# A post-norm decoder layer on eight cores: where the second half of self-attention's scores is issued

## The chip, the cores and the metric

One Trainium2 chip, eight cores. Each core computes one batch element of eight with the same program and the same weights; no data passes between cores. The metric is device time in microseconds (us) of the slowest core.

## The reference

All in float32, for each batch element with T = 128 rows and D = 512 columns:

```python
x = layernorm(x + self_attention(x))          # 32 heads of 16, 8 key/value heads, rotary, causal
x = layernorm(x + cross_attention(x, context))  # 32 heads of 128, 4 key/value heads, 256 keys
x = layernorm(x + experts(x))                 # base 512x512 + 8 rank-16 experts, top 2
```

The change lies in self-attention alone:

```python
q, k = rope(x @ Wq), rope(x @ Wk); v = x @ Wv
scores = where(causal, q @ k.T / 4, min)      # per head, 128 x 128
ctx = softmax(scores) @ v
out = ctx @ Wo
```

## The kernel before, in words

The program is written engine by engine. Each engine runs its own list in the order in which it stands; semaphores tie the lists together, and nothing reorders them. So the order of calls in the block of TensorE, and in the block of VectorE, is the schedule.

**Self-attention** is worked in eight waves, one for each key/value head, with four query heads (4 x 128 columns) in a wave. The scores of a wave fill one bank of PSUM, `SC[w % 4]`, banks 2 to 5. A wave goes through these steps:

- `masked(w)` on TensorE writes the causal mask into the bank (one bf16 matmul of 512 columns). For waves 4 to 7 it waits until the exponentials of wave w - 4 are done, since the bank is theirs.
- `scores(half, slots)` on TensorE adds the scores. The contraction has 32 rows, so wave r of a half uses the rows 32 r to 32 r + 31 of the array (a row group), and up to four waves stand beside each other in it. `half` 0 holds waves 0 to 3, `half` 1 waves 4 to 7.
- `negated_maximum(w)` on VectorE (DVE), then `exponentials(w)` on ScalarE (ACT), four instructions of 128 columns.
- `transpose_probs(w)` on TensorE, four transposes into bank 6 (even waves) or bank 0 (odd waves). It waits for the exponentials of wave w and for the copy of wave w - 2 out of the same bank.
- `probs_copy(w)`, on DVE for waves 1, 3, 5 and on ACT for the others. `exponentials(g)` waits for the transposes of wave g - 2, as `probs` has two buffers.

Two waves make a chunk c. `weigh_values(c)` on TensorE makes the row sums (`onepad`) and the weighted values (`vpad`) with 32 small matmuls once both copies of the chunk are there; `attn_normalized(c)` on DVE is a reciprocal of 128 columns and a product; `project_out(c)` on TensorE multiplies with the output weights. The layer norm follows the last of them.

On ACT the order is exponentials 0, 1, copy 0, exponentials 2, 3, copy 2, exponentials 4, 5, copy 4, exponentials 6, 7, copies 6, 7. It is the same before and after.

**Cross-attention** streams 18 blocks of weights of 1 MB. Each float32 weight is split into a high part (made by ACT, `weights_high`; for the first two blocks by GpSimd, POOL) and a low part (made by POOL, L347), and each product takes three matmuls (L382). Behind self-attention ACT begins with `weights_high(4)`, which POOL waits for.

In the rows below, L373 is the helper of every transpose, L445 is `masked`, L456 is `scores`, L476 is `weigh_values`, L503 is `project_out`, L973 is `negated_maximum`, L759 is `exponentials`, L981 and L983 are `attn_normalized`, L967 is a copy on DVE and L725 one on ACT. A float32 matmul stands as two records, so `scores` of four waves are x16, `scores` of two are x8.

Of the kernel before, what the change touches and what calls it, by code (L numbers as in the profile page):

```python
# [34 lines left out]
NS = KV  # L35
# [42 lines left out]
def decoder(nc, x, xt_in, context, sa_wq, sa_wkv, sa_wo, stream, lora, base_b, table, out):  # L78
    with ExitStack() as ctx:
# [136 lines left out]
        def PT(w):  # L216

            return bank[6] if w % 2 == 0 else bank[0]

        def SUM(c):  # L220

            return (bank[1] if c < C - 1 else bank[3])[:, 0:T]

        def AT(c):

            return bank[1][:, T:2 * T] if c < 2 else bank[2][:, 0:T] if c == 2 else bank[5][:, 0:T]
# [4 lines left out]
        def PT_COPIED(w):  # L231

            if w in DVE_WAVES:
                return pt_copied_dve, DVE_WAVES.index(w) + 1
            return pt_copied, ACT_WAVES.index(w) + 1

        def chunked(ap):
            return ap[:, :].rearrange("p (c n) -> p c n", c=C)
# [131 lines left out]
        def _(pe):  # L370
            def transpose_blocks(dst, srcs):
                for j, s in enumerate(srcs):
                    last = pe.transpose(dst[:, j * P:(j + 1) * P], s, ident[:])  # L373
                return last
# [65 lines left out]
            def masked(waves):  # L440

                for w in waves:
                    if w >= NS // 2:
                        pe.wait_ge(exp_done, w - NS // 2 + 1)
                    pe.matmul(SC[w % (NS // 2)][:], identb[:], maskb[:].unsqueeze(1).to_broadcast([P, GS, T]),  # L445
                              start=True, stop=False, skip_group_check=True)

            def scores(half, slots):


                pe.wait_ge(kt_copied, 1)
                pe.wait_ge(qt_copied, half + 1)
                for j in range(2):
                    for r in slots:
                        rows = slice(r * QUAD, (r + 1) * QUAD)
                        mm = pe.matmul(SC[r][:, 2 * j * T:2 * (j + 1) * T], qt[rows, 2 * half + j, :], kt[rows, half, :],  # L456
                                       start=False, stop=(j == 1), skip_group_check=True)
                        if j == 1:
                            mm.then_inc(s_ready, 1)

            def transpose_probs(w):
                pe.wait_ge(exp_done, w + 1)
                if w == 0:

                    pe.wait_ge(qt_copied, 1)
                elif w >= 2:
                    pe.wait_ge(*PT_COPIED(w - 2))
                transpose_blocks(PT(w), [probs[:, w % 2, j, :] for j in range(GS)]).then_inc(pt_ready, 1)

            def by_quadrant(o, c, stationary):  # L470


                for e in range(2):
                    for quad in range(4):
                        w, i = 2 * c + quad // 2, 2 * (quad % 2) + e
                        mm = pe.matmul(o[quad * QUAD:(quad + 1) * QUAD, 0:T], stationary(w, (1 - e) * HD),  # L476
                                       pt[:, w % 4, i, :], start=(e == 0), stop=(e == 1), skip_group_check=True)
                return mm

            def weigh_values(c):  # L480

                for w in (2 * c, 2 * c + 1):
                    pe.wait_ge(*PT_COPIED(w))
                if c == 0:

                    pe.wait_ge(qt_copied, 2)
                    pe.wait_ge(made, 11)
                elif c < C - 1:
                    pe.wait_ge(at_copied, c)
                if c == 2:  # L490

                    pe.wait_ge(exp_done, 5)
                if c == C - 1:

                    pe.wait_ge(exp_done, NS)
                by_quadrant(SUM(c), c, lambda w, o: onepad[:, o:o + QUAD]).then_inc(sum_ready, 1)
                by_quadrant(AT(c), c, lambda w, o: vpad[:, w, o:o + QUAD]).then_inc(at_ready, 1)

            def project_out(c):
                pe.wait_ge(at_copied, c + 1)  # L500
                if c == 0:
                    pe.wait_ge(wo_in, 16)
                mm = pe.matmul(WO_ACC[:], attn_t[:, c, :], wo[:, c, :], start=False, stop=(c == C - 1),  # L503
                               skip_group_check=True)
                if c == C - 1:
                    mm.then_inc(proj_ready, 1)
# [124 lines left out]
            transpose_q(1)  # L631
            transpose_probs(1)
            masked((4, 5))
            scores(1, (0, 1))
            transpose_probs(2)
            weigh_values(0)
            transpose_probs(3)
            masked((6, 7))
            scores(1, (2, 3))
            transpose_probs(4)  # L640
            weigh_values(1)
            transpose_probs(5)
            project_out(0)
            transpose_probs(6)
            transpose_probs(7)
            weigh_values(2)
# [270 lines left out]
        def _(dve):  # L917
            chain = [0]

            def link(ins):  # L920

                chain[0] += 1
                ins.then_inc(dve_chain, 1)
                dve.wait_ge(dve_chain, chain[0])
# [37 lines left out]
            def probs_copy(g):  # L962
                dve.wait_ge(pt_ready, g + 1)
                if g >= 4:

                    dve.wait_ge(at_ready, g // 2 - 1)
                dve.tensor_copy(pt[:, g % 4], chunked(PT(g))).then_inc(pt_copied_dve, 1)  # L967

            def negated_maximum(g):
                dve.wait_ge(s_ready, g + 1)  # L970
                if g >= len(SC):
                    dve.wait_ge(exp_done, g - len(SC) + 1)
                dve.tensor_reduce(smax[:, g % len(SC), :], chunked(SC[g % len(SC)]), AX_X, ALU.max, negate=True)\  # L973
                    .then_inc(max_set, 1)

            def attn_normalized(c):
                dve.wait_ge(sum_ready, c + 1)
                if c < 2:

                    dve.wait_ge(at_ready, c + 1)  # L980
                link(dve.reciprocal(share_of[:, c % 2, :], SUM(c)))  # L981
                dve.wait_ge(at_ready, c + 1)
                dve.tensor_tensor(attn_t[:, c, :], AT(c), share_of[:, c % 2, :], ALU.mult).then_inc(at_copied, 1)  # L983
# [108 lines left out]
            queries_scaled(1)  # L1092
            negated_maximum(3)
            probs_copy(1)
            negated_maximum(4)
            negated_maximum(5)
            attn_normalized(0)
            probs_copy(3)
            negated_maximum(6)
            negated_maximum(7)  # L1100
# [113 lines left out]
```

## Time and profile before

| | us |
|---|---|
| median of 3 runs | 144.76 |
| lowest and highest of them | 143.06, 146.98 |
| time of the profiled execution | 145.48 |
| its span on core 0, the slowest | 143.7 |
| spans of the other seven cores | 139.0 to 140.4 |
| granted TensorE clock, mean: core 0, and the others | 0.969, and 0.994 to 0.998 |

The span runs from the first to the last instruction of a core; the time of the execution is 1.78 us longer than the span of its slowest core. The granted clock is a share of full speed, 2.4 GHz; 0.50 is 1.2 GHz. On core 0, TensorE is busy for 133.3 us of the span, POOL for 106.3, ACT for 94.0 and DVE for 86.2. One execution of each kernel is profiled, on all cores.

### The profile page before, as it was taken

The numbers are of one execution on the slowest core, as the hardware profiler recorded it, in microseconds if no ns is written. First come the engines' busy times: TensorE is split into PE (matmuls) and PEld (weight loads), VectorE is DVE, ScalarE is ACT, GpSimd is POOL, SyncE is SP. The second block draws the span as 40 slices with busy tenths as digits, with TensorE's granted clock in tenths as the row PEclk, the third lists the DMA queues.
The fourth block names the chain that finished last, engine by engine and source line by source line (L and its number), as shares of the span: only waits on it lengthen the run. The fifth ranks groups of instructions, "written<-read, shape, count | busy, mean of one in ns | idle before, by whom it ended". The sixth has DMA issues, their size and how long they took to land.

```text
span 143.7 us, 2478 instructions; the slowest of 8 cores (139.0 to 143.7 us)
## 1 busy us (share of the span) xinstructions
PE 133.3 (93%) x838; PEld 104.9 (73%) x838; DVE 86.2 (60%) x203; ACT 94.0 (65%) x228; POOL 106.3 (74%) x109
## 2 busy tenths in 40 slices
PE   7798599999999999999999999999999999899950
PEld 2386257665888888898998899889988888655730
DVE  0023854756732155978667776686678688727742
ACT  4002664589579699999788887987895534414351
POOL 6006999914998889999999999999999999200000
PEclk9999965999999999999999999999999999999997
DMA  4799999946074483675585567559642000000002
GB/s 104 186 359 308 279 324 349 358 139 237 5 239 144 201 276 66 246 228 151 205 290 155 180 255 235 160 196 287 185 158 113 0 0 0 0 0 5 0 0 73
DMA packets 4770, 24.06 MB, mean 167 GB/s; under 512 B 659, under 2 KB 915, under 8 KB 2326
## 3 DMA queue, kind: packets, MB, share of 16 engines
q1 hardware_dynamic: 4614, 23.77, 51.3%
q8 instruction: 7, 0.11, 0.3%
q10 hardware_dynamic: 144, 0.13, 0.3%
q14 instruction: 5, 0.04, 0.1%
HBM read 23.64 MB, written 0.26 MB: 166 GB/s over the span
## 4 chain that ended last, share of the span: by engine, by line
PE 77%; DVE 12%; DMA 5%; issue 2%; ACT 1%; SPq 1%; DVEq 0%
PE bank L382 53%; PE bank L373 12%; DMA wq<-in_wq 5%; PE bank L476 3%; PE bank L456 3%; PE bank L503 2%; PE bank L417 2%; DVE qrot L953 1%; DVE stats L990 1%; PE bank L445 1%; DVE smax L973 1%; DVE share_of L981 1%; DVE xol L927 1%; PE bank L708 1%; SPq L284 1%
## 5 line engine op out<-in xcount | busy, mean ns | idle before, releaser
L347 POOL TENSOR_TENSOR wl<-raw,wh 128x512 fp32r<-128x512 f32 x72 | 90.3, 1291 | 7.3 <-ACT wh L725 6.6
L725 ACT ACTIVATE wh<-raw 128x512 fp32r<-128x512 f32 x64 | 35.5, 631 | 0.0
L725 ACT ACTIVATE xpth<-bank 128x512 fp32r<-128x512 f32 x16 | 9.6, 600 | 14.1 <-PE bank L373 14.0
L382 PE MATMUL bank<-wh,xtl 128*128 128x512 f32 x40 | 17.0, 426 | 0.0
L382 PE MATMUL bank<-wh,xth 128*128 128x512 f32 x40 | 15.8, 394 | 0.0
L382 PE MATMUL bank<-wl,xth 128*128 128x512 f32 x40 | 15.7, 393 | 0.0
L1066 DVE TENSOR_SCALAR xp<-bank,xsum 128x256 f32<-128x256 f32 x32 | 14.0, 480 | 0.6
L812 ACT ACTIVATE bank<-bank,xmax 128x256 f32<-128x256 f32 x32 | 14.3, 447 | 0.0
L382 PE MATMUL bank<-wh,xol 128*128 128x512 f32 x32 | 13.0, 406 | 0.2
L1057 DVE TENSOR_REDUCE xmax<-bank 128x2 f32<-128x512 f32 x16 | 11.0, 686 | 3.7 <-PE bank L382 3.7
L1078 DVE CAST xoh<-bank 128x256 fp32r<-128x256 f32 x16 | 6.8, 422 | 10.3 <-PE bank L382 10.3
L927 DVE TENSOR_TENSOR xptl<-bank,xpth 128x512 fp32r<-128x512 f32 x16 | 11.0, 688 | 3.1 <-ACT xpth L725 3.0
L382 PE MATMUL bank<-wh,xoh 128*128 128x512 f32 x32 | 12.5, 391 | 0.0
L382 PE MATMUL bank<-wl,xoh 128*128 128x512 f32 x32 | 12.5, 391 | 0.0
L759 ACT ACTIVATE probs<-bank,smax 128x128 f32<-128x128 f32 x32 | 8.9, 378 | 3.6 <-DVE smax L973 2.3
L373 PE MATMUL bank<-ident,xp 128*128 128x128 f32 x64 | 9.7, 274 | 0.3 <-DVE xp L1066 0.3
L382 PE MATMUL bank<-kh,xql 128*128 128x256 f32 x32 | 9.5, 297 | 0.0
L382 PE MATMUL bank<-xpth,vl 128*128 128x256 f32 x32 | 9.2, 289 | 0.1
L382 PE MATMUL bank<-kh,xqh 128*128 128x256 f32 x32 | 9.1, 284 | 0.0
L382 PE MATMUL bank<-kl,xqh 128*128 128x256 f32 x32 | 9.0, 283 | 0.0
L382 PE MATMUL bank<-xpth,vh 128*128 128x256 f32 x32 | 9.0, 282 | 0.0
L382 PE MATMUL bank<-xptl,vh 128*128 128x256 f32 x32 | 9.0, 282 | 0.0
(152 smaller groups left out, 283.8 us busy)
## 6 DMA issues: line engine op xcount, KB each, us to landing
raw<-in_stream SPq DMA_DIRECT2D x18, 1024.0 KB, 5.3
wq<-in_wq SPq DMA_DIRECT2D x4, 256.0 KB, 6.7
raw<-in_stream SPq DMA_DIRECT2D x2, 512.0 KB, 9.3
wo<-in_wo SPq DMA_DIRECT2D x1, 1024.0 KB, 16.1
raw<-in_lora SPq DMA_DIRECT2D x1, 528.0 KB, 3.3
wkv<-in_wkv SPq DMA_DIRECT2D x2, 256.0 KB, 4.8
xt<-in_xt SPq DMA_DIRECT2D x1, 256.0 KB, 3.4
cx_raw<-in_context SPq DMA_DIRECT2D x1, 256.0 KB, 7.2
```

The source lines that it names most:

```text
L347: pool.tensor_tensor(piece(wl, n, j), piece(raw, n, j), piece(wh, n, j).bitcast(F32), ALU.subtract).then_inc(w_split, 1)
L373: last = pe.transpose(dst[:, j * P:(j + 1) * P], s, ident[:])
L382: mm = pe.matmul(o, l, r, start=(first and i == 0), stop=(last and i == len(ops) - 1), skip_group_check=True)
L456: mm = pe.matmul(SC[r][:, 2 * j * T:2 * (j + 1) * T], qt[rows, 2 * half + j, :], kt[rows, half, :], start=False, stop=(j == 1), skip_group ...
L476: mm = pe.matmul(o[quad * QUAD:(quad + 1) * QUAD, 0:T], stationary(w, (1 - e) * HD), pt[:, w % 4, i, :], start=(e == 0), stop=(e == 1), sk ...
L725: return act.activation(o, i, ACT.Copy, scale=scale)
L759: last = act.activation(probs[:, g % 2, i, :], SC[g % len(SC)][:, i * T:(i + 1) * T], ACT.Exp, bias=smax[:, g % len(SC), i:i + 1])
L812: last = act.activation(s, s, ACT.Exp, bias=xmax[:, u % 2, j:j + 1], accum_out=xsum[:, u % 2, 0, j:j + 1])
L927: return dve.tensor_tensor(o, whole, high.bitcast(F32), ALU.subtract)
L1057: dve.tensor_reduce(xmax[:, u % 2, :], XS[u % 2][:, :].rearrange("p (j k) -> p j k", j=2), AX_X, ALU.max, negate=True).then_inc(xmax_set, 1)
L1066: last = dve.tensor_scalar(xp[:, u % 2, j, :], XS[u % 2][:, j * KEYS:(j + 1) * KEYS], xsum[:, u % 2, 1, j:j + 1], None, ALU.mult)
L1078: link(dve.tensor_copy(xoh[:, u % 2], XO[:, 0:2 * T]))
```

## The change

On TensorE, the scores of waves 4 to 7 are no longer issued in two calls of two row groups (waves 4, 5 ahead of the transposes of wave 2, waves 6, 7 ahead of those of wave 4) but in one call of four row groups. It stands behind `masked((6, 7))`, and that behind `weigh_values(0)`. `weigh_values(1)` now stands ahead of the transposes of wave 4, and `project_out(0)` ahead of those of wave 5. On DVE, `attn_normalized(0)` moves ahead of the maxima of waves 4 and 5. No instruction is added or removed.

```diff
@@ TensorE
             transpose_probs(1)
             masked((4, 5))
-            scores(1, (0, 1))
             transpose_probs(2)
             weigh_values(0)
+            masked((6, 7))
+            scores(1, range(NS // 2))
             transpose_probs(3)
-            masked((6, 7))
-            scores(1, (2, 3))
+            weigh_values(1)
             transpose_probs(4)
-            weigh_values(1)
+            project_out(0)
             transpose_probs(5)
-            project_out(0)
             transpose_probs(6)
             transpose_probs(7)
             weigh_values(2)
@@ DVE
             probs_copy(1)
+            attn_normalized(0)
             negated_maximum(4)
             negated_maximum(5)
-            attn_normalized(0)
             probs_copy(3)
```

## Rows read from the trace of the kernel before

**Rows 1.** Cores of the execution: span, mean granted TensorE clock.

```profile
core 0: 143.7 us, clock 0.969
...
core 2: 140.4 us, clock 0.994
```

**Rows 2.** Core 1, one stretch: length, busy time (instructions) by engine, clock, DMA share, GB/s.

```profile
40.00:110.00 70.00, 70.00 (x428) 62.19 (x427) 47.52 (x101) 58.80 (x143) 68.79 (x55) 1.00 0.59 189
```

**Rows 3.** Core 1, TensorE in order of time: start, length, instructions [idle before].

```profile
12.38 1.15 PE L456 MATMUL bank<-kt,qt 32*128 32x256 f32 x16
...
15.44 0.66 PE L373 MATMUL bank<-ident,probs 128*128 128x128 f32 x4 [1.28 <-ACT probs L759]
...
17.07 0.59 PE L445 MATMUL bank<-maskb,identb 128*128 128x512 bf16 x2
17.59 1.13 PE L456 MATMUL bank<-kt,qt 32*128 32x256 f32 x8
18.66 0.66 PE L373 MATMUL bank<-ident,probs 128*128 128x128 f32 x4
19.24 0.64 PE L476 MATMUL bank<-pt,onepad 128*32 128x128 f32 x16
...
22.92 0.64 PE L476 MATMUL bank<-pt,onepad 128*32 128x128 f32 x16
...
23.93 0.66 PE L373 MATMUL bank<-ident,probs 128*128 128x128 f32 x4
24.42 1.02 PE L503 MATMUL bank<-wo,attn_t 128*128 128x512 f32 x2
...
26.16 0.63 PE L373 MATMUL bank<-ident,probs 128*128 128x128 f32 x4 [0.28 <-DVE pt L967]
```

**Rows 4.** Core 1, ScalarE in order of time.

```profile
14.24 2.17 ACT L759 ACTIVATE probs<-bank,smax 128x128 f32<-128x128 f32 x8 [2.00 <-DVE smax L973]
...
16.94 2.17 ACT L759 ACTIVATE probs<-bank,smax 128x128 f32<-128x128 f32 x8
19.35 0.60 ACT L725 ACTIVATE pt<-bank 128x512 f32<-128x512 f32 x1 [0.24 <-PE bank L373]
19.84 2.31 ACT L759 ACTIVATE probs<-bank,smax 128x128 f32<-128x128 f32 x8
23.03 0.60 ACT L725 ACTIVATE pt<-bank 128x512 f32<-128x512 f32 x1 [0.88 <-PE bank L373]
```

**Rows 5.** Core 1, VectorE in order of time.

```profile
13.52 1.29 DVE L973 TENSOR_REDUCE smax<-bank 128x4 f32<-128x512 f32 x2 [2.19 <-PE bank L456]
...
17.77 0.68 DVE L967 COPY pt<-bank 128x512 f32<-128x512 f32 x1
...
20.46 0.96 DVE L981 RECIPROCAL share_of<-bank 128x128 f32<-128x128 f32 x1 [0.41 <-PE bank L476]
...
21.66 0.68 DVE L967 COPY pt<-bank 128x512 f32<-128x512 f32 x1
...
25.34 0.68 DVE L967 COPY pt<-bank 128x512 f32<-128x512 f32 x1
```

**Rows 6.** Core 0, one stretch, with the columns of Rows 2.

```profile
20.00:22.00 2.00, 2.00 (x10) 1.17 (x9) 0.36 (x2) 0.67 (x3) 1.92 (x3) 0.50 1.00 360
```

**Rows 7.** Core 0, the chain that ended last, in order of time: start, length, what.

```profile
18.79 0.82 PE bank L445 x2
19.61 2.00 PE bank L456 x8
21.62 1.04 PE bank L373 x4
22.66 1.87 PE bank L476 x32
...
30.87 0.63 PE bank L373 x4
```

**Rows 8.** Core 0, waits of POOL: total us, times, longest.

```profile
POOL wl L347 <- ACT wh L725: 6.6, 3, 5.0
```

## The prediction

> **What bounds the kernel now.** I read the spans of the cores first: core 0 stands alone at 143.7 us with a clock of 0.969, the next slowest, core 2, ends at 140.4 [rows 1]. Then the busy times by stretch: behind self-attention TensorE is busy for 70.00 of 70 us [rows 2], and the waits show POOL with time to spare (on core 0 it waited 6.6 us for ScalarE, and TensorE never for it) [rows 8]. ACT, and through it POOL, starts that part when the copies of self-attention are done, so what self-attention loses or wins should move everything behind it by the same amount. The question is when the last transposes (wave 7) start: 26.16 on core 1 [rows 3]. For this I take core 1, whose clock stays full, and read its three engines side by side; core 0 shows what a low clock adds.
>
> From 17.07 to 26.16 TensorE on core 1 is nearly closed: each piece starts as the one before it lets go, with only a 0.28 us wait, for a copy on DVE, at the end [rows 3]. ScalarE has some air: it waits 0.24 and 0.88 us for transposes ahead of its copies of waves 2 and 4 [rows 4]. So TensorE is the bound of this stretch by a small margin, and the chain scores, maximum, exponentials, transposes, copy runs just beside it.
>
> **What is removed.** Two calls of scores with eight records take 1.07 us each from start to next start (17.59 to 18.66); one with sixteen takes 1.15 us [rows 3]. So TensorE's work falls by about 1.07 us. The masks, transposes and sums are the same in number.
>
> **What is moved, worked out on core 1.** Pitches from start to next start: masks of two waves 0.52 (17.07 to 17.59), transposes 0.58 ahead of weighing (18.66 to 19.24) and 0.49 otherwise (23.93 to 24.42), weighing 1.01 (22.92 to 23.93) [rows 3]. Hand-offs: exponentials to transposes 1.20 from the start of a wave (14.24 to 15.44), transposes to a copy on ACT 0.69 (18.66 to 19.35), that copy to the next exponentials 0.49 (19.35 to 19.84), scores to maximum 1.14 for four row groups (12.38 to 13.52), weighing to the reciprocal 1.22 (19.24 to 20.46), reciprocal to the next instruction of DVE 1.20 (20.46 to 21.66), end of a copy on DVE to TensorE 0.14 (26.02 to 26.16) [rows 3 to 5]. One wave's exponentials take 1.08 (a half of 2.17), two maxima 1.29 with 0.61 for the first [rows 4, 5].
>
> Up to the masks of waves 4 and 5, done at 17.59, nothing changes. Then:
> - Transposes of wave 2: its exponentials start at 16.94, so they can start at 18.14. TensorE waits 0.55 us that the scores used to fill.
> - Weighing 0 at 18.72 (the copy of wave 1 ends at 18.45 [rows 5]); masks of 6 and 7 at 19.73. They wait for the exponentials of wave 3, done at about 19.2: no stall. I cost this new wait at nothing; its cover is weighing 0 with 0.5 us to spare.
> - Scores of four waves at 20.25, the first maximum at 21.4. Before, exponentials 4 had started at 19.84; now they start when that maximum is out, 0.65 to 0.7 us later, at 22.1. That is **2.3 us later**, though ACT has been free since about 19.7.
> - attn_normalized(0) ahead of the maxima: it can start at 18.72 + 1.22 = 19.94 and ends at 21.15, before the scores are there. It costs nothing; left behind the maxima it would have pushed the copy of wave 3.
> - The copy of wave 3 stands behind the maxima of 4 and 5, so it runs from 22.65 to 23.3. Weighing 1 waits for it and starts at 23.45, and TensorE has been idle since the transposes of wave 3 (20.25 + 1.08 + 0.5 = 21.8): about 1.6 us. Queued behind this wait are the transposes of wave 4, which could have started at 23.3.
> - Transposes of wave 4 at 23.45 + 1.01 = 24.45, copy of wave 4 at 25.15 (ACT has waited 0.8 us, since 24.35), exponentials 6 at 25.65, 7 at 26.73. project_out(0) and the transposes of wave 5 (25.8) fit in between, and exponentials 7 find their buffer free at 26.5.
> - Transposes of wave 6 at 26.85, of wave 7 at 26.73 + 1.20 = 27.93.
>
> Before it was 26.16, so an undisturbed core loses **1.77 us**. The split of it: exponentials 4 start 2.3 later, and half a microsecond comes back since the old order ended on DVE's copy of wave 5 (0.28) and on TensorE, not on exponentials 7. The freed 1.07 us of TensorE turns into idle time. What follows (weighing 2 and 3, project_out, layer norm, cross-attention) is untouched and shifts with it. No DMA is moved and no queue of SP or POOL is passed; POOL starts its low parts later but had the 6.6 us on core 0 without harm [rows 8].
>
> The trace shows ScalarE and DVE as the slower hands: a wave needs 1.08 us of exponentials and about 0.65 of a maximum, while all four waves' scores are out of TensorE in 1.14 [rows 3 to 5]. The Trainium skill, page TensorEngine Tiling (Array Packing), section PSUM Bottleneck, says the same as a rule: "Tiling speeds up TensorE but not PSUM evacuation". By it, packing the scores denser wins nothing once their readers set the pace.
>
> **The clock.** On core 0 it stands at 0.50, that is at 1.2 GHz, in the midst of this stretch [rows 6]. TensorE's pieces then took 0.8 to 0.9 for the masks, 2.00 for eight scores records, 1.04 for transposes, 1.87 for weighing [rows 7], and from the masks to the transposes of wave 7 core 0 needed 12.1 us (18.79 to 30.87) where core 1 needed 9.1 (17.07 to 26.16): about 3.1 us more [rows 3, 7]. After the change, with the same dip, the chain to the first maximum is transposes 1.04, weighing 1.87, masks 0.9 and scores 2.1 = 5.9 instead of 3.28: 2.6 more. Four row groups at the low clock aren't in the trace: between 1.15 (no slower) and 4.0 (two times 2.00); I take 2.1, since eight records also took 2.00 low against 1.07 full, and four groups cost what two do. So a core with the dip loses 1.77 + 2.6 - 3.1 = **1.3 us**.
>
> **The sum.** Profiled execution: 145.48, with core 0 dipped as slowest, gives 146.8; without a dip on any core, core 2's 140.4 + 1.77 + the 1.78 outside the span = 144.0. The median of the runs shown is 0.7 below the profiled time. 144.76 + 1.3 = 146.1 for a dipped slowest core, 144.76 + 1.77 = 146.5 for one whose clock stays. I say 146.3, up 1.1%.
>
> **Rivals.**
> - *The clock suffers more* (0.27). What preceded the dip on core 0 was idle time (1.28 us ahead of the first transposes, as on all cores, and another wait soon after). The new order adds 0.55 us of idle time right behind it and 1.6 us later, and the cores that kept the clock in this execution were close to the same pattern. Price: if the slowest core of the middle run had no dip and now has one, 1.77 + 2.6 = 4.4; if the dip only lasts on through weighing 1 and the transposes of wave 4, 1.3 + 0.9 + 0.5 = 2.7. That is 147.5 to 149.1; I say 148.2. Against it: seven of eight cores came through 1.28 us idle unharmed.
> - *TensorE stays the bound* (0.08), the other side: the 1.07 us come out and the time is 143.7. It decides if exponentials 4 may start later without the end noticing, that is by less than ScalarE's idle time, 0.24 + 0.88 = 1.12 us [rows 4]. For it: the old order is nearly closed on TensorE. Against it: I get 2.3 us, twice the allowance.
> - *The scores don't run four abreast* (0.04): behind the masks of 6 and 7 with DVE and ACT at other banks they take two times 1.07, 1.0 more on the path: 147.3. Against it: the first half's sixteen records in 1.15.
> - *No dip in the middle run* (0.11), where there was one in the runs before: 144.0.
> - The forecast as worked out has 0.50, with a range of its own from 145.2 to 147.4 (down to the four-group scores at 1.15 under a low clock; the 4.0 end would give 148.0 and is left to the range; and a third of a microsecond for each of the hand-offs taken from neighbours).
>
> **Range and chances.** 144.1 to 148.6: it leaves out the faster rival, half of the case without a dip and the worst of the clock. Within 2% (2.9 us) is what a measurement of this kernel can tell from no change. Slower by over that (above 147.66): most of the clock rival, a part of the narrow scores and of the forecast's upper end, 0.30. Faster by over it (below 141.87) needs more than all the idle time found here: 0.03. Same: 0.67.
>
> **What would show it.** In the trace after, on a core with full clock: sixteen records of scores in some 1.15 us, beginning 3.2 us behind the masks of 4 and 5 (it was 0.5); ScalarE idle for over 2 us ahead of exponentials 4 and waiting some 0.8 ahead of the copy of wave 4; TensorE idle for about 1.6 us ahead of weighing 1, released by DVE's copy of wave 3; the transposes of waves 6 and 7 released by ScalarE; the stretch from the masks to the transposes of wave 7 at 10.9 us instead of 9.1. I would be wrong if exponentials 4 began less than 1.2 us later than before, or if the part behind self-attention gave the loss back, which would show as TensorE waiting for less there, though it hardly waits at all.

## The result

Over 20 runs of each kernel the changed one takes 146.03 us in the median (144.48 to 160.64), the one before 145.86 (142.75 to 147.27). The ratio is 1.0118, with a 95% interval of 1.0065 to 1.0171: slower by 1.2%. It is more than the 0.1% between the two medians because it leaves out every run that is over 1.5% above the fastest of its own kernel, and that takes out 13 of the 20 runs of the kernel before and 3 of the 20 of the changed one.

The profiled execution took 146.00 us, with spans of 141.0 to 144.2. Core 1 of it, engine by engine, against [rows 3 to 5]. TensorE, start and length in us:

```profile
18.10 0.59 PE L445 MATMUL bank<-maskb,identb 128*128 128x512 bf16 x2
19.13 0.66 PE L373 MATMUL bank<-ident,probs 128*128 128x128 f32 x4 [0.43 <-ACT probs L758]
...
20.73 0.61 PE L445 MATMUL bank<-maskb,identb 128*128 128x512 bf16 x2
21.26 1.15 PE L456 MATMUL bank<-kt,qt 32*128 32x256 f32 x16
22.34 0.65 PE L373 MATMUL bank<-ident,probs 128*128 128x128 f32 x4
24.41 0.64 PE L476 MATMUL bank<-pt,onepad 128*32 128x128 f32 x16 [1.42 <-issue]
...
25.43 0.66 PE L373 MATMUL bank<-ident,probs 128*128 128x128 f32 x4
...
27.80 0.66 PE L373 MATMUL bank<-ident,probs 128*128 128x128 f32 x4 [0.43 <-ACT probs L758]
28.84 0.66 PE L373 MATMUL bank<-ident,probs 128*128 128x128 f32 x4 [0.38 <-ACT probs L758]
...
33.59 0.80 PE L382 MATMUL bank<-wh,cxl 128*128 128x512 f32 x1
```

ScalarE of the same core:

```profile
17.87 2.24 ACT L758 ACTIVATE probs<-bank,smax 128x128 f32<-128x128 f32 x8
19.87 0.72 ACT L724 ACTIVATE pt<-bank 128x512 f32<-128x512 f32 x1
23.15 2.18 ACT L758 ACTIVATE probs<-bank,smax 128x128 f32<-128x128 f32 x8 [2.56 <-DVE smax L972]
26.12 0.60 ACT L724 ACTIVATE pt<-bank 128x512 f32<-128x512 f32 x1 [0.79 <-PE bank L373]
26.61 2.17 ACT L758 ACTIVATE probs<-bank,smax 128x128 f32<-128x128 f32 x8
```

VectorE of the same core:

```profile
20.93 0.96 DVE L980 RECIPROCAL share_of<-bank 128x128 f32<-128x128 f32 x1 [1.63 <-PE bank L476]
...
22.43 1.29 DVE L972 TENSOR_REDUCE smax<-bank 128x4 f32<-128x512 f32 x2 [0.21 <-PE bank L456]
23.63 0.68 DVE L966 COPY pt<-bank 128x512 f32<-128x512 f32 x1
```

Count each start from the masks at 18.10. Exponentials 4 start 5.05 us behind them, after ScalarE has stood idle for 2.56 us; before, they started 2.77 us behind them [rows 3, 4]. The idle 1.42 us ahead of weighing 1 stands as "issue", but the copy of wave 3 on DVE ends at 23.63 + 0.68 = 24.31 and weighing 1 starts 0.10 later: that is the releaser. The transposes of wave 4 wait behind it, and ScalarE's copy of wave 4 for them (0.79). The transposes of wave 7 start 10.74 us behind the masks instead of 9.09. TensorE is now idle four times in a stretch in which it had one wait of 0.28.

**A ruler.** From the start of the masks of waves 4 and 5 to the first matmul of cross-attention's keys (18.10 to 33.59) it is 15.47 to 15.53 us on all eight cores, and in the kernel before 13.81 to 13.82 on seven; the eighth, core 0 with its low clock, took 16.97. The change costs 1.69 us on a core with full clock, within 0.05, while the times of the kernel before scatter by 4.5 us. The experiments are read with this "stretch" first, and with the time second. A "dip" below is a time in which the granted clock stands at 0.50, that is at 1.2 GHz.

### The profile page after: what moved, and what is told of

Same layout as the page of the kernel before. It is cut to its first block, busy times and chain, and to the rows that moved or that the text cites. A ratio compares the mean times of both kernels' runs of the same rounds, so it can differ in the third digit from the quotient of the medians.

```text
span 144.2 us, 2477 instructions; the slowest of 8 cores (141.0 to 144.2 us)
## 1 busy us (share of the span) xinstructions
PE 130.6 (91%) x838; PEld 103.5 (72%) x838; DVE 85.7 (59%) x203; ACT 93.5 (65%) x228; POOL 106.4 (74%) x109
## 4 chain that ended last, share of the span: by engine, by line
PE 75%; DVE 8%; DMA 5%; ACT 5%; issue 3%; SPq 1%; ACTq 0%
PE bank L382 53%; PE bank L373 11%; DMA wq<-in_wq 5%; ACT probs L758 3%; PE bank L417 3%; PE bank L476 3%; PE bank L503 2%; PE bank L456 2%; DVE stats L989 1%; DVE xol L926 1%; PE bank L707 1%; SPq L284 1%; DVE xoh L1077 1%; DVE xptl L926 0%; DVE xmax L1056 0%
## 5 line engine op out<-in xcount | busy, mean ns | idle before, releaser
L724 ACT ACTIVATE xpth<-bank 128x512 fp32r<-128x512 f32 x16 | 9.6, 600 | 14.1 <-PE bank L373 14.1
```

The lines of the kernel that those rows point to most:

```text
L724: return act.activation(o, i, ACT.Copy, scale=scale)
```

## The experiments

All of them ran beside the kernel before; their ratios are to its times in the same session. "Stretch" is that of cores with full clock in it.

**The order behind the scores, undone in the changed kernel:**

```diff
             scores(1, range(NS // 2))
             transpose_probs(3)
-            weigh_values(1)
             transpose_probs(4)
-            project_out(0)
+            weigh_values(1)
             transpose_probs(5)
+            project_out(0)
```

> The changed kernel with TensorE's old order behind the scores: transposes of wave 4 ahead of weighing 1, those of wave 5 ahead of project_out(0). Theory: the transposes of wave 4 no longer stand behind weighing 1 (which waits for DVE's copy of wave 3), ScalarE's copy of wave 4 follows its exponentials with no wait of 0.8 us, so exponentials 6 start 0.8 us earlier (7.7 behind the masks instead of 8.5) and the stretch is 14.7 us. Half of the loss of 1.7 us is then this order's, half that of the late scores. Rival (the late scores alone cost it): unchanged, 15.5.

Stretch 14.79 to 14.84 us, exponentials 6 at 7.54 to 7.59 behind the masks; ratio of the times 0.9888 (0.9812 to 0.9964) to the kernel before. ScalarE on core 0:

```profile
22.41 2.18 ACT L758 ACTIVATE probs<-bank,smax 128x128 f32<-128x128 f32 x8 [2.56 <-DVE smax L972]
24.43 0.65 ACT L724 ACTIVATE pt<-bank 128x512 f32<-128x512 f32 x1
24.91 2.24 ACT L758 ACTIVATE probs<-bank,smax 128x128 f32<-128x128 f32 x8
```

The wait of 0.79 ahead of the copy is gone, that of 2.56 ahead of exponentials 4 stays. The rival falls: 0.7 of the 1.69 us are the price of weighing ahead of transposing.

**The same part alone, on the kernel before:**

```diff
             scores(1, (2, 3))
-            transpose_probs(4)
             weigh_values(1)
-            transpose_probs(5)
+            transpose_probs(4)
             project_out(0)
+            transpose_probs(5)
```

> The kernel before with one part of the change alone: weighing 1 ahead of the transposes of wave 4, project_out(0) ahead of those of wave 5; the scores stay in two pairs at their old places. Theory: exponentials 4 start as in the kernel before (2.8 us behind the masks), but ScalarE's copy of wave 4 waits a weighing longer (0.88 + about 1.0 us), so exponentials 6 start 1.0 later and the stretch is 14.6 us, +0.8. Rival (the order behind the scores is without effect, all of the loss is the late scores'): 13.8.

Stretch 14.54 to 14.55, +0.73 us; exponentials 4 at 2.77 as before, exponentials 6 at 7.57 instead of 6.45. ScalarE on core 1 shows where it goes: the wait ahead of the copy of wave 4 is 2.00 us, not 0.88 [rows 4].

```profile
20.54 2.31 ACT L759 ACTIVATE probs<-bank,smax 128x128 f32<-128x128 f32 x8
24.84 0.60 ACT L725 ACTIVATE pt<-bank 128x512 f32<-128x512 f32 x1 [2.00 <-PE bank L373]
```

The two experiments agree: 0.7 us for this part from either side, and 0.98 (14.80 less 13.82) for the late scores together with DVE's move.

**DVE's move undone in the changed kernel:**

```diff
             probs_copy(1)
-            attn_normalized(0)
             negated_maximum(4)
             negated_maximum(5)
+            attn_normalized(0)
             probs_copy(3)
```

> The changed kernel with attn_normalized(0) back behind the maxima of waves 4 and 5. Theory: in the new order of TensorE the move ahead is free (it runs while DVE waits for the scores) and it keeps the copy of wave 3 early; undone, that copy comes 1.2 us later, weighing 1 with it, and all behind it: 16.7 us. Exponentials 4 don't move. Rival (the exponentials alone set the end): unchanged, 15.5.

Stretch 16.67 us on the three cores whose clock stayed full, as worked out; ratio 1.0142 (1.0070 to 1.0214). The surprise was the other five. Core 7, TensorE's wait, and then by stretches (length, busy time by engine, granted clock, DMA share, GB/s):

```profile
24.57 0.66 PE L476 MATMUL bank<-pt,onepad 128*32 128x128 f32 x16 [2.61 <-DVE pt L966]
```

```profile
24.00:25.00 1.00, 0.42 (x16) 0.46 (x20) 1.00 (x3) 0.30 (x2) 1.00 (x2) 1.00 1.03 344
25.00:28.00 3.00, 3.00 (x31) 2.10 (x23) 1.92 (x4) 0.83 (x3) 2.84 (x4) 0.51 0.97 336
```

TensorE had just waited 2.61 us for the copy of wave 3, and then its clock stood at 0.50 (1.2 GHz) for 3.4 us; the stretch was 18.04 to 18.14 us on the four cores with this dip alone in it and 18.53 on core 5, which had another ahead of its scores. So idle time can have a second price, 1.4 us here, which the sum of waits doesn't contain. Behind the 1.42 us wait of the changed kernel no core fell, in three profiles of it with eight cores each.

**The four row groups split into two calls:**

```diff
-            scores(1, range(NS // 2))
+            scores(1, (0, 1))
+            scores(1, (2, 3))
```

> Measured on cores with full clock, from the start of the masks of waves 4 and 5 to the first matmul of cross-attention's keys; this stretch is 13.8 us in the kernel before and 15.5 in the changed one. Here the changed kernel has its four-abreast scores split again into two calls of two row groups, at the same place. Theory (the chain scores, maximum, exponentials, copy sets the pace): the first pair is out as early as the four were, so exponentials 4 start as before (5.1 us behind the masks); only the transposes of wave 3 move back by 1.07 us, and with them the copy of wave 3 that weighing 1 waits for, by about 0.4 us: 15.9, time +0.4 on the changed kernel. Rival (TensorE's work is what counts): the whole 1.07 us come back, 16.6.

Both expected stretches missed; that exponentials 4 stay at 5.05 to 5.09 came out as worked out. The stretch is 15.47 to 15.52, that of the changed kernel, and TensorE on core 1 needed no longer for the scores:

```profile
21.06 1.16 PE L456 MATMUL bank<-kt,qt 32*128 32x256 f32 x16
22.15 0.65 PE L373 MATMUL bank<-ident,probs 128*128 128x128 f32 x4
```

Two pairs that stand next to each other in the queue take 1.16 us together, where one alone had taken 1.13 [rows 3]. So the saving of 1.07 us comes from the pairs being neighbours, not from the one call; and this kernel could not say what the saving is worth.

**Scores as early as the masks allow**, with the old order behind them and on DVE (where `attn_normalized(0)` goes back behind the maxima of waves 4 and 5). Against the changed kernel, TensorE:

```diff
             masked((4, 5))
             transpose_probs(2)
-            weigh_values(0)
             masked((6, 7))
             scores(1, range(NS // 2))
+            weigh_values(0)
             transpose_probs(3)
-            weigh_values(1)
             transpose_probs(4)
-            project_out(0)
+            weigh_values(1)
             transpose_probs(5)
+            project_out(0)
```

> Four row groups at once as early as the masks allow: transposes of wave 2, masks of 6 and 7, scores, then weighing 0; behind them TensorE's old order (transposes of wave 4 ahead of weighing 1) and DVE's old order. Theory (the chain through the exponentials): scores start right behind the exponentials of wave 3 and two masks, exponentials 4 start 4.6 us behind the masks of 4 and 5 instead of 5.1, exponentials 6 0.5 earlier than with the scores behind weighing 0 (7.6): 7.1 to 7.6; the stretch is 14.3 if DVE lets it, 15.1 if the copy of wave 3 behind attn_normalized(0) holds weighing 1 back. Rival (packing pays once it isn't placed late): 13.8 or less.

Stretch 14.67 to 14.72 us on cores with full clock: between the two values given, since DVE's copy holds weighing 1 back by 0.60 us and not by 1. Exponentials 4 start at 4.26 to 4.32 and exponentials 6 at 7.25 to 7.30. Even placed as early as this, four abreast is 0.9 us behind the two separate pairs. An order of DVE without the 0.60 us wasn't run; if all of it came back, the stretch would be 14.1 us, still behind 13.8 (an estimate). TensorE on core 1 shows why it can't come earlier: the second mask waits for the exponentials of wave 3, whose bank it writes.

```profile
18.37 0.38 PE L445 MATMUL bank<-maskb,identb 128*128 128x512 bf16 x1
18.91 0.39 PE L445 MATMUL bank<-maskb,identb 128*128 128x512 bf16 x1 [0.16 <-ACT probs L758]
19.23 1.15 PE L456 MATMUL bank<-kt,qt 32*128 32x256 f32 x16
```

**The changed kernel again, for its clock.** Times and stretches don't agree: with the pairs side by side the ratio to the kernel before is 0.9896 (0.9829 to 0.9963), at a stretch 1.7 us longer, and with the scores early it is 0.9857 (0.9798 to 0.9917), at 0.9 us longer. The loss of every core and the time of the slowest are two things, and the clock is what may lie between: each of the five runs of the kernel before that the 0.9896 is taken against had at least one core with a mean clock of 0.966 to 0.969, and none of the four with the pairs side by side had a core under 0.975.

> The changed kernel once more, with the kernel before beside it. On cores with full clock it is 1.7 us longer than the kernel before; yet in the runs so far the slowest core of the kernel before was each time one with a mean clock of 0.966 to 0.969, at 143.8 to 145.0 us against 140.1 for cores without a dip, while the changed kernel's dipped cores stand at 0.977 to 0.982 and 144.2 us against 142.0. Theory A (the changed order makes a clock dip shorter and so cheaper, which pays back most of the 1.7 us): median within 0.5 us of the kernel before, its dipped cores again mostly at or above 0.975, those of before below it. Rival B (dips are as long in both, the runs so far are chance): the slowest core is 1.3 to 1.7 us longer than before, with clocks of 0.967 in both.

Time 147.83 against 147.34, ratio 1.0059 (0.9999 to 1.0119). Inconclusive for the clocks: on this chip it stood at 0.81 for parts of cross-attention, on all eight cores of this profile (here core 2) and on 22 of the 24 in the three other profiles taken there, and the mean of a core no longer tells a dip in self-attention.

```profile
58.00:62.00 4.00, 4.00 (x25) 3.69 (x24) 3.46 (x9) 3.88 (x12) 4.00 (x4) 0.81 0.71 262
```

Once more, with full clock in cross-attention:

> The changed kernel beside the kernel before again, since on the last chip the granted clock fell to 0.81 in cross-attention on most cores and hid what was asked. Theory A (cores without a dip lose 1.7 us, but a dip of the clock to 0.50 in self-attention costs less in the changed order): where cross-attention keeps the full clock, dipped cores of the changed kernel show a mean clock of 0.975 or more, those of before under 0.975, and the medians lie within 0.7 us. Rival B (same dips in both): the changed kernel is 1.2% longer by the medians of all runs too.

Both conditions of theory A are met:

| cores by mean granted clock | kernel before, 17 runs | changed kernel, 12 runs |
|---|---|---|
| 0.985 and more: number, median span | 107, 140.0 us | 83, 141.6 us |
| 0.975 to 0.985 | 5, 142.8 us | 13, 143.7 us |
| under 0.975 | 24, 144.1 us | 0 |
| median time | 145.88 | 145.57 |

In 15 of the 17 runs of the kernel before at least one of the eight cores is under 0.975, and each time it is the slowest core of the run. In the changed kernel no core is; in its first 20 runs, leaving out the one of 160.64 us, it was one of 152. So the number that is reported, the slowest core, is in the kernel before the time of a dipped core, 4.1 us above its neighbours; in the changed kernel dipped cores are 2.1 above theirs. The cores lose 1.6 us, the slowest core nothing. In profiles the dip to 0.50 lasted 6.8 us in the kernel before and 10.2 us in the one with the new order behind the scores alone (core 4, first fence), and 3.4 us in the changed one (core 7, second fence). Half of the clock lost for 3.4 of 142 us takes 0.012 off a core's mean, and 6.8 us take 0.024 (an estimate): so the means tell the two apart where there is no profile.

```profile
18.00:20.00 2.00, 1.70 (x7) 1.43 (x8) 1.82 (x5) 1.31 (x5) 1.92 (x2) 0.50 0.99 344
20.00:24.00 4.00, 4.00 (x22) 2.20 (x24) 1.91 (x4) 1.38 (x6) 3.84 (x6) 0.50 1.05 334
24.00:28.00 4.00, 4.00 (x42) 2.59 (x36) 1.87 (x4) 2.55 (x9) 3.84 (x5) 0.51 0.98 326
```

```profile
18.00:20.00 2.00, 1.04 (x10) 0.81 (x9) 2.00 (x3) 1.27 (x5) 1.92 (x3) 0.96 1.06 356
20.00:22.00 2.00, 2.00 (x8) 1.00 (x6) 1.41 (x3) 2.00 (x8) 1.92 (x3) 0.50 0.93 299
22.00:24.00 2.00, 2.00 (x35) 1.37 (x34) 0.11 (x1) 0.67 (x2) 1.92 (x3) 0.69 1.05 328
24.00:26.00 2.00, 1.94 (x22) 1.14 (x20) 1.77 (x4) 0.00 (x0) 1.92 (x3) 1.00 1.04 328
```

The stretch of this core 7 was 16.34 us, 0.85 above its neighbours; core 0 of the kernel before lost 3.15 in its own.

**Idle time filled.** Both of these dips, and that of the kernel before, set in 1.0 to 2.1 us behind the start of the first transposes. Ahead of these stands TensorE's wait for the first exponentials (1.28 us [rows 3], on every core). A second wait, for the rotated queries, follows them, and on these three cores it had begun before the clock fell and was 0.49 to 0.96 us long. On core 0 of the kernel before, whose clock fell at 18.70:

```profile
17.91 0.44 PE L373 MATMUL bank<-ident,qrot 128*128 128x128 f32 x2 [0.49 <-DVE qrot L953]
```

So the first wait is filled: five matmuls that nobody reads, into a bank that is free there:

```diff
             project_q(1, (3,))
+            warm_up(5, bank[6])
             transpose_probs(0)
```

In the kernel before, on the chip with the clock at 0.81:

> The kernel before with five bf16 matmuls of 512 columns, read by nobody, in TensorE's idle time of 1.28 us ahead of the transposes of wave 0 (bank 6, free there); they take some 1.07 us by the start-to-start time of such matmuls at the kernel's begin. Theory A (the long dip on one core a run is born of this idle time, and sets the time of the kernel before): the dips below 0.975 go, the slowest core falls from about 144.5 to about 141, the time from some 146.3 to 142.8 us, 2.4% less; on cores without a dip the stretch from the masks to the keys stays at 13.8 us. Rival B (the dip comes from elsewhere, as from the transposes or the waits for weights): time as before. Rival C (the fillers end late and push the transposes of wave 0): +0.1 to 0.3 us on every core.

146.97 against 147.34 us, with nothing to be decided; stretch 13.81 to 13.82 on all eight cores, and no core with 0.50 in self-attention. The fillers are hidden: the transposes of wave 0 start 3.05 to 3.06 us behind the scores of the first half on every core, with them and without. So rival C falls. In the changed kernel, same chip:

> The same fillers in the changed kernel. Theory A: the dips that begin here go, but its other idle times (0.45 and 1.42 us) stay; cores without a dip are at 142.0, so the slowest is at about 142.7 to 143.5 and the time is 144.5 to 145.2 us, 0.6 to 1.0% less than the changed kernel; it is then behind the filled kernel before by the full 1.7 us of the chain. Rival B: as the changed kernel, 146.

147.53 us, ratio 1.0112 (1.0027 to 1.0197), stretch 15.48 to 15.52, no core with 0.50 in self-attention. The expected gain in time wasn't seen; with the clock at 0.81 on six of the eight cores it isn't decided either way. The kernel before, filled, on a chip with full clock:

> The kernel before with the five fillers ahead of the transposes of wave 0, once more, for the same reason; on the last chip its eight profiled cores had no dip to 0.50 in self-attention. Theory A (the long dip is born of that idle time and sets the time of the kernel before): no core with a mean clock of 0.965 to 0.97 unless cross-attention shows 0.81, slowest core about 141 and time 142.8, 2.4% less than before on the same chip. Rival B (the dips come elsewhere): time as before within 0.5%.

143.14 us against 145.88, ratio 0.9816 (0.9760 to 0.9871). All 48 cores of six runs are at 0.985 or more, with a median of 140.2, and the slowest core's median is 141.4 instead of 144.1. Theory A holds: the long dip needs that idle time, and it was worth 2.7 us of the median. The ratio is taken against all 17 runs of the kernel before, 15 of them with a core under 0.975. The only one of the 17 in which every core is at 0.985 or more took 142.93 us, so where no core dips the fillers gain nothing.

**Shortening the chain instead of TensorE's work.** Transposes of wave 5 ahead of weighing 1, and DVE's copy of wave 5 ahead of attn_normalized(1), in the kernel before:

```diff
             transpose_probs(4)
-            weigh_values(1)
             transpose_probs(5)
+            weigh_values(1)
             project_out(0)
...
-            attn_normalized(1)
             probs_copy(5)
+            attn_normalized(1)
```

> The kernel before with a small reordering that the chain of exponentials asks for: transposes of wave 5 ahead of weighing 1, and DVE's copy of wave 5 ahead of attn_normalized(1), so that the transposes of wave 7 don't wait for that copy. The scores stay in pairs. Theory: exponentials 4 and 6 start as before (2.8 and 6.45 us behind the masks), the 0.28 us wait ahead of the transposes of wave 7 goes, the stretch is 13.55 us instead of 13.8. In time that is 0.3 us, below what can be measured. Rival (something else is late next, such as attn_normalized(1) ahead of weighing 2): 13.8.

Stretch 13.42 to 13.43 us on all eight cores, 0.12 better than worked out; the time, 147.67 against 147.34, was taken on the chip with the clock at 0.81 and says nothing. With the fillers:

> The reordering that took the stretch from 13.8 to 13.4 us on every core of the last chip, with the fillers: both effects together. Stretch 13.4 us on cores without a dip; time 0.4 us under the filled kernel before, so 142.4 on a chip with full clock in cross-attention, 2.7% less than before. If the fillers don't matter: 0.3% less than before.

Stretch 13.42 to 13.43; 142.58 us, ratio 0.9743 (0.9694 to 0.9792): the best of all, 2.6% under the kernel before by the ratio and 2.3% by the medians of all runs. Nearly all of it is the dip that is gone; the reordering alone is worth the 0.4 us of the stretch, and the median span of cores at 0.985 or more is 139.8 us against 140.2 with the fillers alone. TensorE on core 3, with the fillers ending 0.1 us ahead of the transposes and no wait up to the last transposes (x8 are waves 6 and 7 together):

```profile
14.79 1.25 PE L397 MATMUL bank<-const-bfloat16-1.0 128*1 128x512 bf16 x5
16.14 0.66 PE L373 MATMUL bank<-ident,probs 128*128 128x128 f32 x4
...
17.67 0.59 PE L445 MATMUL bank<-maskb,identb 128*128 128x512 bf16 x2
...
25.93 1.06 PE L373 MATMUL bank<-ident,probs 128*128 128x128 f32 x8
```

## Why the prediction was right, and where it wasn't

Time 146.3 forecast, 146.03 measured; up 1.1% forecast, ratio 1.0118. That both fit is in part luck. The forecast was added to 144.76, the median of three runs, and the median of 20 is 145.86: against that the time rose by 0.17 us, not by 1.5. And the ratio fits because it leaves out the slower runs of the kernel before. Those that it keeps took 144.76 us or less, and in the 17 runs above all with a dipped core took 145.22 or more; so it most likely compares runs without the long dip, and shows what an undisturbed core loses (1.69 us are 1.2%). What was forecast for a dipped core, the other half of the sum, was wrong.

- **The loss of an undisturbed core**: 1.77 us forecast, 1.69 measured; the two experiments on the order behind the scores and the one on DVE's order hit their values within 0.1 us. The mechanism is shown: the chain through the exponentials sets the pace, and the freed 1.07 us of TensorE became idle time.
- **Four row groups abreast**: sixteen records took 1.15 us and started 3.16 us behind the masks (3.2 forecast), so the rival that they don't run abreast falls.
- **Single steps, from the masks**: exponentials 4 at 5.0 (measured 5.05 to 5.10), weighing 1 at 6.4 (6.31), exponentials 6 at 8.6 (8.51 to 8.56), transposes of wave 7 at 10.86 (10.72 to 10.78), ScalarE's wait ahead of the copy 0.8 (0.79). TensorE's idle time ahead of weighing 1 was 1.42, not 1.6, and that ahead of the transposes of wave 2 0.43 to 0.47, not 0.55: each is counted from the last instruction's end, and I had counted from pitches.
- **DVE's move costs nothing, and undone would push the copy of wave 3**: shown, 1.18 us.
- **What follows shifts by the same amount**: the stretch ends with the keys of cross-attention, and on core 1 TensorE is busy for 70.00 of the 70 us from 40 on, as before [rows 2]; the median span of undipped cores rose by 1.6.
- **The scores' saving of 1.07 us**: the size is right, the reason was not asked. Pairs next to each other would have done the same.
- **"A core with the dip loses 1.3 us" failed.** I gave the changed order the dip of the one before, 2.6 us in the stretch. It measured 0.85 and 1.0 on the two dipped cores of the third profile and 0.3 on the one of the second, since the dip was 3.4 us long instead of 6.8. By medians of spans a dipped core went from 144.1 to 143.7: it lost nothing. The 2.1 us for four row groups at the low clock was never tested, as on these three cores the clock was back ahead of the scores, which took 1.15 us. What the dip cost before was misread too: 12.1 less 9.1 is 3.0, and the row that I counted from starts at 18.79, while the masks start at 18.62; from there it is 12.25 us, 3.15 more than on core 1. The sum for a dipped slowest core, 146.1, is near the measured median by chance.
- **The rival that the clock suffers more** (0.27) went the other way: no core of 96 was under 0.975 where 24 of 136 had been. I argued from the added idle time, 0.43 and 1.42 us; in the experiment with 2.61 us this argument did hold, on five of eight cores.
- **TensorE stays the bound** (0.08): refuted by exponentials 4, 2.3 us later where 1.12 were allowed.

The rule from the Trainium skill (TensorEngine Tiling (Array Packing), section PSUM Bottleneck) agrees with the traces: the readers of the scores set the pace, also with the four abreast placed as early as the masks let them (14.7 against 13.8 us).

**Open:** why the dip is shorter in the new order. It isn't the four row groups, since late pairs side by side had no core under 0.975 in four runs either; and the old pairs with the new order behind them kept the long one. With the four abreast placed early no core was under 0.975 in four runs. (With DVE's move undone 6 of 32 were; the two such cores of its profile had two dips of 3.4 us each.) What separates the kernels is whether the scores stand together behind the masks of waves 6 and 7 or apart. That TensorE's work in those microseconds decides when the clock comes back is possible, but wasn't isolated.

That the wait of 1.28 us is needed for the long dip is shown; that it is enough isn't, and the profiles show what most cores that pass it unharmed lack: the second wait. In the ten profiles without fillers it was 0.49 us or longer on 23 of 80 cores, and 7 of these dipped within 2.2 us of the first transposes; of the other 57, one did. With the fillers 6 of 32 cores had this second wait, and none dipped. Filling or removing the second wait alone wasn't tried.

## What to carry to other kernels

Before packing an engine's work denser, follow the results to their readers: if batching makes the first result later, the chain behind it pays, and the engine only gains idle time. Ahead of a long wait in a queue look for work that could have been issued in front of it (here the transposes of wave 4). And where the metric is the slowest of many cores, look at the granted clock of each core in each run before a schedule is blamed: one dipped core in eight was worth more than the whole reordering, and filling a known idle time with matmuls that nobody reads took it away at no cost that the rows show.

## What the hardware showed that I had not expected

- Two calls of scores with two row groups each, issued one behind the other, took 1.16 us together, a single one 1.13, and one call with four row groups 1.15.
- Dips of TensorE's clock from 1.00 to 0.50 in self-attention lasted 3.4 us 13 times in the profiles, and once each 6.8 and 10.2 us, the last two with TensorE busy throughout but for one wait. In 17 runs of the kernel before, the mean clock was under 0.975 on 24 of 136 cores, in 12 runs with the fillers, of two kernels on the same chip, on none of 96.
- In the four profiles from one chip the granted clock stood at 0.81 for pieces of 3.3 to 15.1 us behind self-attention, with TensorE busy for 4.00 of 4 us in the piece shown; in the other ten profiles it did not.
